# Splitting the negated row maxima before they are turned, and cutting the value product of eleven attention units in two

## The chip, the cores and the metric

The kernel runs on one core of one Trainium2 chip. The metric is the device time of one execution in microseconds (us), the median of several runs; lower is better. The core has five engines with queues of their own: TensorE (PE, whose weight loads are listed apart as PEld), VectorE (DVE), ScalarE (ACT), GpSimd (POOL) and SyncE (SP), which here only starts transfers.

## The reference

Two transformer layers over 2048 tokens of width 256. Layer 0 is a modulated layer norm, attention with 16 heads of width 16 over all 2048 tokens, and a feed-forward part with a shared expert and 8 routed ones of which each token takes two; layer 1 is a linear attention with a ReLU and a linear layer with binarised weights. The change touches only the attention of layer 0:

```python
def _L0_attn_ref(x, Wq, bq, Wk, bk, Wv, bv):
    B, N, D, H = (8, 128, 256, 16)
    d = D // H
    Bn, Nn, Dn = x.shape                       # 1, 2048, 256
    q = (x @ Wq + bq).reshape(Bn, Nn, H, d)
    k = (x @ Wk + bk).reshape(Bn, Nn, H, d)
    v = (x @ Wv + bv).reshape(Bn, Nn, H, d)
    scores = jnp.einsum('bnhd,bmhd->bnmh', q, k) / math.sqrt(d)
    att = jax.nn.softmax(scores, axis=2)
    attval = jnp.einsum('bnmh,bmhd->bnhd', att, v).reshape(Bn, Nn, Dn)
    return attval + x
```

## The kernel before

The attention is worked in 16 units (`NU`), each of four heads (`G`) and 512 queries (`CH`). The softmax subtracts the exact row maximum, so a unit needs the maxima of its 4 x 512 rows before its first score. Every unit runs through 16 tiles `t` of 128 keys (`MT`). In the 13 units up to the fourteenth all engines do the same in each tile:

- PE computes the scores of the unit's four heads transposed (keys on partitions, 512 queries in the columns), each into one bank of PSUM: `score(k)`, line 678. Heads 0 and 2 use partitions 0 to 63 of the array, heads 1 and 3 partitions 64 to 127, so that two such products can run side by side. Between them stand the products for the row maxima of the *next* unit (`maxima`, line 654), two pairs per tile, which lie `LEAD` = 5 tiles ahead: from tile 11 on they belong to the unit after the next. At the end of the tile comes `weigh`, line 706: the product of the *previous* tile's probabilities with the values, four heads beside each other in 32 columns of the array each, 512 columns of plain float32, which takes two instructions per head. It accumulates in bank 7 over all 16 tiles.
- ACT takes the exponential of each score bank (line 1180). Scores use banks 4, 5, 6 in turn, and the count starts anew in every unit; a score waits until the exponential that last read its bank is done, and the first score of a unit waits for all exponentials of the unit before.
- DVE reduces each pair of maxima products (line 1399), banks 0 to 3.

The maxima take this way to the next unit (functions `negative_max`, `turn_max`, `split_max`, `store_max`). After the pair of tile 10, DVE reduces them to `nmx` (128 query rows x 16 columns) and turns them in 32 x 32 blocks into `nmT`. POOL splits that into a part rounded to float32r and the rest (`nmp`, two pieces). SP then starts 16 transfers (`store_max`, line 394), for two halves of the partitions, two parts and four groups of 32 queries, of 1 KB each, into two rows below the queries in `qst`; the key rows opposite to them are ones, so that the score product subtracts the maximum by itself. The first score of a unit waits for all 16 (`nm_in`).

SP's order in a unit is written out by hand: zero blocks of a buffer, the queries of a later unit (`load_q`, line 382), 16 transfers that bring the attention's output back by heads (`move_attention`, line 404), then `store_max`. POOL's order: `gate_attention`, `split_max`, `add_attention`, with preparations for the feed-forward part between them. DVE turns the output of a finished unit (`leave_output`) in tile 1 of the next.

Units fourteen to sixteen differ: the sixteenth has no maxima left to find and uses four score banks (4, 5, 6, 3); beside the last two units PE transposes and multiplies for the router (`turn1`, `logits`, line 781), fed by POOL (`input_rest`, line 2111).

Of the kernel before, what the change touches and what calls it, by code (L numbers as in the profile page):

```python
# [22 lines left out]
G = 4  # L23
# [45 lines left out]
MAX_LOADS = 2 * NM * NQ  # L69


def build(nc, x_in, wq, bq, wk, bk, wv, bv, routerT, gate_w, up_w, down_w, sg_w, sg_b, su_w, su_b,
# [18 lines left out]
    with ctx:  # L91
# [21 lines left out]
        nmp = new("nmp", [P, NM, QD], F32R)  # L113
# [225 lines left out]
        def _(sp):  # L339
# [46 lines left out]
            def store_max(slot, halves=range(2)):  # L386

                for b in halves:
                    for m in range(NM):
                        row = HALF * b + KR + m  # L390
                        rows = qst[row:row + 1, slot, :, :].bitcast(F32).rearrange("p k (j n) -> p (k j) n", j=TPC)
                        for q in range(NQ):
                            at_ = QD * q + MI // 2 * b
                            sp.dma_start(rows[:, :, QD * q:QD * (q + 1)],
                                         nmp[at_:at_ + MI // 2, m, :].bitcast(F32)).then_inc(nm_in, 16)
# [70 lines left out]
            sp.wait_ge(nm_s, 1)  # L466
# [5 lines left out]
            for v in range(2, G):  # L472
                load_q(v, 0)
                sp.wait_ge(q_in, 16 * LOADS * (v + 1))
                if v >= G - 1:
                    move_attention(v - G + 1)
                sp.wait_ge(nm_s, v)
                store_max(v - 1)
                sp.wait_ge(nm_in, 16 * MAX_LOADS * v)
            for v in range(G, NU):  # L480
# [7 lines left out]
                sp.wait_ge(nm_s, v)  # L488
# [12 lines left out]
            sp.wait_ge(nm_s, NU)  # L501
# [49 lines left out]
        def _(pe):  # L551
# [106 lines left out]
            def unit(u, g, ahead, first=False, beside=None, banks=(4, 5, 6)):  # L658

                pe.wait_ge(nm_in, (u + 1) * (16 * MAX_LOADS))  # L660
                for t in range(MT):
# [8 lines left out]
                    def score(k):  # L670
                        n = G * t + k
                        bank = banks[n % len(banks)]
                        if n >= len(banks):
                            pe.wait_ge(p_s, u * (G * MT) + n - len(banks) + 1)
                        elif n == 0 and not first:
                            pe.wait_ge(p_s, u * (G * MT))
# [27 lines left out]
            def weigh(g, t):  # L704
# [3 lines left out]
                last.then_inc(pv_s, 1)  # L708

# [43 lines left out]
            for u in range(1, NU - 3):  # L753
                unit(u, u % NG, 2)
# [350 lines left out]
        def _(act):  # L1105
# [66 lines left out]
            def unit(u, first, ahead, exps={}, banks=(4, 5, 6)):  # L1172
                for t in range(MT):
                    if t in exps:
                        router_exp(exps[t])
                    for k in range(G):
# [3 lines left out]
                        nc.scalar.activation(prob[:, t % 2, k, :], ps[:, banks[(G * t + k) % len(banks)], :], ACT.Exp,  # L1180
# [122 lines left out]
        def _(dve):  # L1303
# [8 lines left out]
            for b_sb in (bg, bu, nmx):  # L1312
                last = nc.vector.memset(b_sb[:], 0.0)
# [87 lines left out]
            def negative_max(v):  # L1401
                dve.wait_ge(mx_read, (v + 1) * (2 * MI))
                nc.vector.tensor_reduce(nmx[:, 0:MI], mxp[:], AX.X, ALU.max, negate=True).then_inc(nmx_s, 1)

            def turn_max(v):
# [19 lines left out]
            def unit(u, first, ahead, beside=None):  # L1425
                for t in range(MT):
# [5 lines left out]
                    if run:  # L1432
                        for p in range(2):
                            reduce_pair(i, p, v * (2 * MI) + 2 * i + p)
                    if t + LEAD == MI - 1 and ahead >= 1:
                        negative_max(u + 1)
                        turn_max(u + 1)
# [15 lines left out]
            dve.wait_ge(bias0, 1)  # L1453
            turn_max(0)
            for i in range(LEAD):
                for p in range(2):
                    reduce_pair(i, p, 2 * MI + 2 * i + p)
            unit(0, True, 2)
# [463 lines left out]
        def _(pool):  # L1922
# [332 lines left out]
```

## Time and profile before

| | us |
|---|---|
| runs before | 1067.28, 1059.07, 1060.94 |
| median | 1060.94 |
| the profiled execution, own time | 1071.35 |
| its span, first to last instruction | 1069.6 |
| PE busy | 993.9 (93%) |
| DVE busy | 843.3 (79%) |
| ACT busy | 659.0 (62%) |
| POOL busy | 309.4 (29%) |

The profiled execution is one execution with the profiler on; its span leaves 1.75 us of its own time outside. The units of the attention fill it from 107.9 us (first score) to 803 us. PE is counted busy from a matmul's start to its modelled end, so a busy PE may still have stretches in which the array streams nothing. PEld is the weight load ahead of each matmul; times in square brackets are idle time of that row's engine ahead of an instruction, and what ended it.

### The profile page before, as it was taken

The page shows a single profiled execution, that of the slowest core. Times are in us where ns is not written, and L with a number is a line of the kernel's source. Part 1 is how long each engine was busy: PE and PEld are TensorE (multiplying, and loading weights), DVE is VectorE, ACT ScalarE, POOL GpSimd, SP SyncE. Part 2 cuts the span into 40 slices and gives each one's busy share as a digit, 9 for nine tenths or more (in the row PEclk, how much of TensorE's full clock was granted, in tenths as well). Part 3 has the DMA queues.
Part 4 walks back from the last instruction along what each step waited for, and adds up shares of the span by engine and source line. Part 5 has one row for each costly group of instructions (what it writes and reads, how often), then busy time and mean ns, then how long its engine had stood idle before and what let it go on. Part 6 is the DMA issues. An engine that isn't in the chain of part 4 may idle for free. (4 is left out here: it accounts for less than half of the span.)

```text
span 1069.6 us, 16676 instructions
## 1 busy us (share of the span) xinstructions
PE 993.9 (93%) x5692; PEld 505.5 (47%) x5692; DVE 843.3 (79%) x1161; ACT 659.0 (62%) x1317; POOL 309.4 (29%) x348
## 2 busy tenths in 40 slices
PE   4998999999999999999999999999889879999867
PEld 3452433333333343333333333333347767898646
DVE  6577799889999999999999989996455674566786
ACT  2413677777777777777777777777664324455312
POOL 3284965000000041000000000015644831036553
PEclk9989699999999999999999999999889889999798
DMA  5798300006101101101011011020001215336211
GB/s 173 226 154 104 122 16 7 19 4 187 38 6 41 36 6 39 27 16 38 5 40 36 6 40 33 10 65 6 5 3 26 79 54 173 119 120 183 84 40 59
DMA packets 91912, 65.38 MB, mean 61 GB/s; under 512 B 50199, under 2 KB 79735, under 8 KB 91255
## 3 DMA queue, kind: packets, MB, share of 16 engines
q1 hardware_dynamic: 87126, 54.37, 20.7%
q0 software_dynamic: 3072, 8.39, 2.6%
q10 hardware_dynamic: 1632, 1.58, 0.5%
q8 instruction: 47, 0.77, 0.3%
q14 instruction: 35, 0.28, 0.1%
HBM read 34.93 MB, written 26.74 MB: 58 GB/s over the span
## 5 line engine op out<-in xcount | busy, mean ns | idle before, releaser
L1180 ACT ACTIVATE prob<-ps 128x512 f32<-128x512 f32 x1024 | 528.7, 603 | 168.6 <-PE ps L678 168.6
L1399 DVE TENSOR_REDUCE mxp<-ps 128x2 f32<-128x1024 f32 x480 | 564.5, 1219 | 62.5 <-PE ps L654 59.5
L678 PE MATMUL ps<-qst,kst 50*128 50x512 f32 x1024 | 370.6, 457 | 14.8 <-DMA qst<-nmp 12.6
L678 PEld LDWEIGHTS ps<-qst,kst 50*128 50x128 f32 x1024 | 170.3, 190 | 333.5 <-ACT prob L1180 279.7
L654 PE MATMUL ps<-kst,qst 48*128 48x512 f32 x960 | 291.1, 452 | 2.3 <-DVE mxp L1399 2.3
L706 PE MATMUL ps<-prob,vp 128*32 128x512 f32 x2048 | 279.0, 618 | 0.0
L654 PEld LDWEIGHTS ps<-kst,qst 48*128 48x128 f32 x960 | 119.5, 188 | 27.5 <-DVE mxp L1399 13.1
L2023 POOL TENSOR_TENSOR att_u<-o_x,rec 128x256 f32<-128x256 f32 x16 | 9.9, 621 | 237.0 <-DVE rec L1423 236.8
L1965 POOL CAST nmp<-nmT 128x32 fp32r<-128x32 f32 x16 | 3.4, 210 | 256.3 <-DVE nmT L1410 232.0
L706 PEld LDWEIGHTS ps<-prob,vp 128*32 128x32 f32 x2048 | 40.6, 108 | 65.5 <-ACT prob L1180 45.5
L1448 DVE TENSOR_REDUCE mxp<-ps 128x2 f32<-128x1024 f32 x32 | 39.2, 1226 | 18.0 <-PE ps L731 18.0
L1662 DVE TENSOR_TENSOR hdt<-ps,sgt 128x176 f32<-128x176 f32 x46 | 15.7, 340 | 42.0 <-ACT sgt L1235 36.9
L2184 POOL DMA_INDIRECT yg<-y_slots,slots x32 | 31.9, 998 | 32.3 <-DMA y_slots<-ysb 15.0
L1235 ACT ACTIVATE sgt<-ps 128x176 f32<-128x176 f32 x46 | 14.6, 318 | 41.5 <-PE ps L916 41.5
L916 PE MATMUL ps<-gu_hi,th 128*128 x92 | 34.6, 376 | 2.1 <-DVE tl L1655 1.1
L1342 DVE TENSOR_SCALAR xh<-x,mv,rs 128x256 f32<-128x256 f32 x56 | 24.9, 507 | 12.9 <-POOL rs L1945 12.7
L942 PE MATMUL ps<-d_hi,hh 88*128 x92 | 30.0, 326 | 1.8 <-DVE hl L1666 1.8
L1256 ACT ACTIVATE hTc<-ps,mcol 128x512 f32<-128x512 f32 x12 | 8.9, 775 | 34.9 <-PE ps L759 34.9
L916 PE MATMUL ps<-gu_hi,tl 128*128 x92 | 30.0, 326 | 0.0
L916 PE MATMUL ps<-gu_lo,th 128*128 x92 | 30.0, 326 | 0.0
L2154 POOL DMA_INDIRECT x_slots<-h_tmA,slots x24 | 26.8, 1115 | 7.2 <-issue 6.3
L1210 ACT ACTIVATE hid_hi<-hid 128x512 fp32r<-128x512 f32 (+1 forms) x12 | 7.6, 632 | 33.3 <-DVE hid L1644 33.3
(259 smaller groups left out, 1214.0 us busy)
## 6 DMA issues: line engine op xcount, KB each, us to landing
qst<-q_parts SPq DMA_DIRECT2D x96, 64.0 KB, 2.6
xg<-x_slots SPq DMA_DIRECT2D x46, 128.0 KB, 2.2
y_slots<-ysb SPq DMA_DIRECT2D x46, 128.0 KB
x_slots<-zero SPq DMA_DIRECT2D x10, 512.0 KB, 3.1
kst<-k_parts SPq DMA_DIRECT2D x18, 256.0 KB, 11.9
k_parts<-parts SPq DMA_DIRECT2D x8, 512.0 KB, 4.1
q_parts<-parts SPq DMA_DIRECT2D x8, 512.0 KB, 4.9
qst<-nmp SPq DMA_DIRECT2D x256, 1.0 KB
```

The costliest lines, as they stand in the source:

```text
L654: last = nc.tensor.matmul(ps[:, 2 * p + b, :], qst[rows, g, a, P * j:P * (j + 1)], kst[rows, GP * g + a, CH * m:CH * (m + 1)], start=True, ...
L678: nc.tensor.matmul(ps[:, bank, :], kst[rows, GP * g + k // 2, P * t:P * (t + 1)], qst[rows, g, k // 2, :], start=True, stop=True).then_inc ...
L706: last = nc.tensor.matmul(ps[VW * k:VW * (k + 1), 7, :], vp[:, g, t, k, :], prob[:, t % 2, k, :], start=t == 0, stop=t == MT - 1)
L916: last = nc.tensor.matmul(ps[:, 2 + i % 2, 0:2 * I], a[:, i % 2, k, :], b[:].rearrange("p e k n i -> p (e k n i)")[:, bass.ds(e * GW + k * ...
L942: last = nc.tensor.matmul(ps[:, 6, 0:D], a[:, i % 2, n, :], b[:].rearrange("p e n d -> p (e n d)")[:, bass.ds(e * (2 * D) + n * D, D)], st ...
L1180: nc.scalar.activation(prob[:, t % 2, k, :], ps[:, banks[(G * t + k) % len(banks)], :], ACT.Exp, scale=DH ** -0.5).then_inc(p_s, 1)
L1342: nc.vector.tensor_scalar(dst, x_cols(t), mean, rs, ALU.subtract, ALU.mult).then_inc(xh_s, 1)
L1399: nc.vector.tensor_reduce(own, ps[:, 2 * p:2 * p + 2, :], AX.X, ALU.max).then_inc(mx_read, 1)
L1448: nc.vector.tensor_reduce(own, ps[:, 2 * p:2 * p + 2, :], AX.X, ALU.max).then_inc(mx_read, 1)
L1662: nc.vector.tensor_tensor(hdt[:, i % 2, :], ps[:, 2 + i % 2, I:2 * I], sgt[:, i % 2, :], ALU.mult).then_inc(hdt_s, 1)
L2154: nc.gpsimd.indirect_dma_start(x_slots[part], bass.IndirectOffsetOnAxis(ap=slots[:, PARTS[part][0] + t, k:k + 1], axis=0), h_tm[part][:, t ...
L2184: nc.gpsimd.indirect_dma_start(yg[:, m % YG, :], None, y_slots[part], bass.IndirectOffsetOnAxis(ap=slots[:, TPC * d + j, k:k + 1], axis=0) ...
```

## The change

Three things are altered.

First, the maxima. POOL now splits `nmx` before it is turned: it writes the rounded part and the rest beside each other into one tile of 32 columns, in the order half, part, index. DVE turns that tile, one reduction later than before (after the first pair of tile 11; in the fifteenth unit at once), and waits for POOL ahead of it. SP waits for DVE, not for POOL, and each transfer takes both parts: 16 partitions to two rows, 2 KB, 8 transfers in all.

Second, the score banks. With three banks, the turn 4, 5, 6 runs on over the units (64 scores are no multiple of 3), and the first score of a unit waits like any other for the exponential three before it.

Third, the value product. In units three to thirteen (`u` = 2 to 12), tiles 2 to 15, `weigh` is done in two halves of 256 columns: the first between `score(1)` and `score(2)`, the second after `score(3)`.

```diff
-MAX_LOADS = 2 * NM * NQ
+MAX_LOADS = 2 * NQ
...
-                    for m in range(NM):
-                        row = HALF * b + KR + m
-                        rows = qst[row:row + 1, slot, :, :].bitcast(F32).rearrange("p k (j n) -> p (k j) n", j=TPC)
-                        for q in range(NQ):
-                            at_ = QD * q + MI // 2 * b
-                            sp.dma_start(rows[:, :, QD * q:QD * (q + 1)],
-                                         nmp[at_:at_ + MI // 2, m, :].bitcast(F32)).then_inc(nm_in, 16)
+                    row = HALF * b + KR
+                    rows = qst[row:row + NM, slot, :, :].bitcast(F32).rearrange("p k (j n) -> p (k j) n", j=TPC)
+                    for q in range(NQ):
+                        at_ = QD * q + MI * b
+                        sp.dma_start(rows[:, :, QD * q:QD * (q + 1)], nmT[at_:at_ + MI, :]).then_inc(nm_in, 16)
...
-                sp.wait_ge(nm_s, v)
+                sp.wait_ge(nmT_s, v)
                 store_max(v - 1)
...
                     def score(k):
                         n = G * t + k
-                        bank = banks[n % len(banks)]
-                        if n >= len(banks):
-                            pe.wait_ge(p_s, u * (G * MT) + n - len(banks) + 1)
+                        done = u * (G * MT) + n
+                        bank = banks[(done if len(banks) == 3 else n) % len(banks)]
+                        if len(banks) == 3 and done >= 3:
+                            pe.wait_ge(p_s, done - 2)
+                        elif n >= len(banks):
+                            pe.wait_ge(p_s, done - len(banks) + 1)
                         elif n == 0 and not first:
-                            pe.wait_ge(p_s, u * (G * MT))
+                            pe.wait_ge(p_s, done)
...
                     score(1)
+                    if t in halved:
+                        pe.wait_ge(p_s, u * (G * MT) + G * t)
+                        weigh_half(g if t else (g - 1) % NG, (t - 1) % MT, 0)
                     score(2)
                     next_maxima(1)
                     score(3)
-                    weigh_before()
+                    if t in halved:
+                        weigh_half(g if t else (g - 1) % NG, (t - 1) % MT, 1).then_inc(pv_s, 1)
+                    else:
+                        weigh_before()
...
+            def weigh_half(g, t, half):
+                cols = slice(CH // 2 * half, CH // 2 * (half + 1))
+                for k in range(G):
+                    last = nc.tensor.matmul(ps[VW * k:VW * (k + 1), 7, cols], vp[:, g, t, k, :], prob[:, t % 2, k, cols],
+                                            start=False, stop=False, skip_group_check=True)
+                return last
...
-                unit(u, u % NG, 2)
+                unit(u, u % NG, 2, halved=range(2, MT) if u >= 2 else ())
...
             def turn_max(v):
-                dve.wait_ge(nmx_s, v + 1)
-                if not isinstance(v, int) or v:
-                    dve.wait_ge(nm_s, v)
-                nc.vector.transpose(nmT[:], nmx[:]).then_inc(nmT_s, 1)
+                dve.wait_ge(nm_s, v + 1)
+                if v:
+                    dve.wait_ge(nm_in, v * (16 * MAX_LOADS))
+                nc.vector.transpose(nmT[:], nmp[:].bitcast(F32)).then_inc(nmT_s, 1)
...
                             reduce_pair(i, p, v * (2 * MI) + 2 * i + p)
+                            if i == 0 and p == 0:
+                                turn_max(v - 1)
...
             def split_max(v):
-                pool.wait_ge(nmT_s, v + 1)
-                pool.wait_ge(nm_in, v * (16 * MAX_LOADS))
-                nc.gpsimd.tensor_copy(nmp[:, 0, :], nmT[:]).then_inc(nm_step, 1)
+                split = nmp[:].rearrange("p (b m i) -> p b m i", b=2, m=NM)
+                src = nmx[:, 0:MI].rearrange("p (b i) -> p b i", b=2)
+                pool.wait_ge(nmx_s, v + 1)
+                if v:
+                    pool.wait_ge(nmT_s, v)
+                nc.gpsimd.tensor_copy(split[:, :, 0, :], src).then_inc(nm_step, 1)
                 pool.wait_ge(nm_step, v + 1)
-                nc.gpsimd.tensor_tensor(nmp[:, 1, :], nmT[:], nmp[:, 0, :].bitcast(F32), ALU.subtract).then_inc(nm_s, 1)
+                nc.gpsimd.tensor_tensor(split[:, :, 1, :], src, split[:, :, 0, :].bitcast(F32), ALU.subtract).then_inc(nm_s, 1)
```

ACT's exponentials follow the new turn of the banks, and the fill of `nmx` with zeros at the start is dropped.

## Rows read from the trace of the kernel before

**Rows 1.** Busy times by stretch: us, PE, PEld, DVE, ACT, POOL, PEclk (granted clock), DMA share, GB/s.
```profile
205.00:239.80 34.80, 34.32 (x212) 13.20 (x209) 32.01 (x30) 27.20 (x53) 2.56 (x5) 1.00 0.05 5
109.00:124.00 15.00, 15.00 (x60) 6.61 (x58) 9.36 (x9) 8.57 (x17) 13.62 (x17) 0.50 0.49 167
```

**Rows 2.** Timeline of one tile of the seventh unit: start us, us, engine, line, operation.
```profile
401.98 1.06 PE L706 MATMUL ps<-prob,vp 128*32 128x512 f32 x8
...
402.28 1.22 DVE L1399 TENSOR_REDUCE mxp<-ps 128x2 f32<-128x1024 f32 x1
...
402.43 0.61 PE L706 MATMUL ps<-prob,vp 128*32 128x512 f32 x4
...
402.97 0.50 PE L678 MATMUL ps<-qst,kst 50*128 50x512 f32 x1
...
403.51 2.07 ACT L1180 ACTIVATE prob<-ps 128x512 f32<-128x512 f32 x4 [0.54 <-PE ps L678]
...
403.75 2.36 DVE L1399 TENSOR_REDUCE mxp<-ps 128x2 f32<-128x1024 f32 x2 [0.26 <-PE ps L654]
404.16 0.18 PEld L678 LDWEIGHTS ps<-qst,kst 50*128 50x128 f32 x1 [0.42 <-ACT prob L1180]
...
404.58 0.16 PEld L706 LDWEIGHTS ps<-prob,vp 128*32 128x32 f32 x8 [0.24 <-ACT prob L1180]
```

**Rows 3.** Timeline of PE: an unhindered tile of the sixteenth unit, four banks, no maxima.
```profile
764.11 0.73 PE L678 MATMUL ps<-qst,kst 50*128 50x512 f32 x4
764.77 1.07 PE L706 MATMUL ps<-prob,vp 128*32 128x512 f32 x8
765.76 1.50 PE L678 MATMUL ps<-qst,kst 50*128 50x512 f32 x4
```

**Rows 4.** Timeline of PE before the units: plain float32 products of 512 and 256 columns.
```profile
45.20 1.13 PE L563 MATMUL ps<-wmod_sb,cb 128*128 128x512 f32 x2
46.26 0.49 PE L731 MATMUL ps<-kst,qst 48*128 48x512 f32 x2
...
65.44 1.13 PE L617 MATMUL ps<-wv_sb,hT 128*128 128x256 f32 x4
66.50 0.50 PE L731 MATMUL ps<-kst,qst 48*128 48x512 f32 x2
```

**Rows 5.** Waits of PE (us in total, times, longest); POOL's split among the page's groups.
```profile
PE ps L678 <- DMA qst<-nmp: 12.6, 16, 3.9
...
L1965 POOL CAST nmp<-nmT 128x32 fp32r<-128x32 f32 x16 | 3.4, 210 | 256.3 <-DVE nmT L1410 232.0
```

**Rows 6.** Timelines of DVE and SP: the maxima's way to the eighth unit.
```profile
396.10 3.66 DVE L1399 TENSOR_REDUCE mxp<-ps 128x2 f32<-128x1024 f32 x3
...
396.81 10.83 SPq L394 DMA_DIRECT2D qst<-nmp  x16
...
418.87 10.35 SPq L404 DMA_DIRECT2D att_t<-att_u  x16
```

**Rows 7.** Timeline of PE: the end of the seventh unit and the eighth's first score.
```profile
407.20 1.06 PE L706 MATMUL ps<-prob,vp 128*32 128x512 f32 x8
408.73 0.50 PE L678 MATMUL ps<-qst,kst 50*128 50x512 f32 x1 [0.47 <-DMA qst<-nmp]
```

**Rows 8.** Timelines of SP and PE: the start of the sixteenth unit and the router's second product.
```profile
741.00 10.81 SPq L394 DMA_DIRECT2D qst<-nmp  x16
...
752.90 1.22 PE L678 MATMUL ps<-qst,kst 50*128 50x512 f32 x4 [3.86 <-DMA qst<-nmp]
...
782.96 0.27 PE L781 MATMUL ps<-rw_hi,hT_hi 128*128 128x8 f32 x1 [1.62 <-POOL hT_lo L2111]
```

**Rows 9.** Timeline of PE: short products, one load each.
```profile
763.81 0.25 PE L781 MATMUL ps<-rw_lo,hT_hi 128*128 128x8 f32 x1
763.92 0.25 PE L781 MATMUL ps<-rw_hi,hT_lo 128*128 128x8 f32 x1
...
813.81 0.55 PE L855 MATMUL ps<-chosen,ones_bf 128*128 128x96 bf16 x12
```

More of the change, by code:

```diff
@@ L112, in build @@
         nmx, nmT = new("nmx", [P, QD]), new("nmT", [P, QD])
-        nmp = new("nmp", [P, NM, QD], F32R)
+        nmp = new("nmp", [P, QD], F32R)
         rec = new("rec", [P, MI])
@@ L465, in _ @@
             key_ones(1)
-            sp.wait_ge(nm_s, 1)
+            sp.wait_ge(nmT_s, 1)
             sp.wait_ge(q_in, 16 * LOADS * 2)
@@ L487, in _ @@
                 move_attention(v - G + 1)
-                sp.wait_ge(nm_s, v)
+                sp.wait_ge(nmT_s, v)
                 store_max((v - 1) % NG)
@@ L500, in _ @@
             move_attention(NU - 3)
-            sp.wait_ge(nm_s, NU)
+            sp.wait_ge(nmT_s, NU)
             store_max(NG - 1)
@@ L656, in maxima, with unit @@
                 last.then_inc(mx_ps, 1)
-            def unit(u, g, ahead, first=False, beside=None, banks=(4, 5, 6)):
+            def unit(u, g, ahead, first=False, beside=None, banks=(4, 5, 6), halved=()):
                 pe.wait_ge(nm_in, (u + 1) * (16 * MAX_LOADS))
@@ L1179, in unit @@
                             act.wait_ge(pv_s, u * MT + t - 1)
-                        nc.scalar.activation(prob[:, t % 2, k, :], ps[:, banks[(G * t + k) % len(banks)], :], ACT.Exp,
+                        nc.scalar.activation(prob[:, t % 2, k, :], ps[:, banks[((u * MT if len(banks) == 3 else 0) * G + G * t + k) % len(banks)], :], ACT.Exp,
                                              scale=DH ** -0.5).then_inc(p_s, 1)
@@ L1310, in then @@
                 dve.wait_ge(rows_step, steps[0])
-            for b_sb in (bg, bu, nmx):
+            for b_sb in (bg, bu):
                 last = nc.vector.memset(b_sb[:], 0.0)
@@ L1403, in negative_max @@
                 nc.vector.tensor_reduce(nmx[:, 0:MI], mxp[:], AX.X, ALU.max, negate=True).then_inc(nmx_s, 1)
+                dve.wait_ge(nmx_s, v + 1)
             def turn_max(v):
-                dve.wait_ge(nmx_s, v + 1)
-                if not isinstance(v, int) or v:
-                    dve.wait_ge(nm_s, v)
-                nc.vector.transpose(nmT[:], nmx[:]).then_inc(nmT_s, 1)
+                dve.wait_ge(nm_s, v + 1)
+                if v:
+                    dve.wait_ge(nm_in, v * (16 * MAX_LOADS))
+                nc.vector.transpose(nmT[:], nmp[:].bitcast(F32)).then_inc(nmT_s, 1)
             def leave_output(u):
@@ L1434, in unit @@
                             reduce_pair(i, p, v * (2 * MI) + 2 * i + p)
+                            if i == 0 and p == 0:
+                                turn_max(v - 1)
                     if t + LEAD == MI - 1 and ahead >= 1:
                         negative_max(u + 1)
-                        turn_max(u + 1)
+                        if ahead == 1:
+                            turn_max(u + 1)
                     if t == 2 and not first:
@@ L1452, in _ @@
             negative_max(0)
-            dve.wait_ge(bias0, 1)
-            turn_max(0)
             for i in range(LEAD):
@@ L1457, in _ @@
                     reduce_pair(i, p, 2 * MI + 2 * i + p)
+                    if i == 0 and p == 0:
+                        turn_max(0)
             unit(0, True, 2)
```

## The prediction

> **What bounds the kernel now.** I read the busy times by stretch first. In a stretch of units PE counts 34.32 of 34.80 us, DVE 32.01, ACT 27.20 [rows 1], with the granted clock at 1.00, the upper of TensorE's two levels (2.4 GHz). So PE seems full, yet its busy time runs to modelled ends; the timeline of one tile says what it waits for. The value product starts at 401.98 and again at 404.58, so a tile takes 2.60 us [rows 2]. Followed back: first score 402.97, its exponential starts on ACT 403.51, the fourth score, which needs that exponential's bank, loads at 404.16 after 0.42 us of idle, the value product follows 0.42 later and holds PE for 0.99 until the next first score (401.98 to 402.97). The loop is score, exponential, fourth score, value product: 1.19 + 0.42 + 0.99 = 2.60. PE does other work in the 1.19, but runs out of it before the bank comes free, and then does the fourth score alone.
>
> That PE could go faster shows in the sixteenth unit, where a fourth bank takes the wait away: four scores, paired on the two halves of the array, occupy PE for 0.66 (764.11 to 764.77) and the value product for 0.99 (to 765.76) [rows 3]. DVE needs 2.36 for a tile's two reductions back to back [rows 2], a start every 1.14 when nothing is awaited (2.36 less the 1.22 of one alone), so 2.28 a tile.
>
> The second loss is between units. The seventh unit's last value product starts at 407.20, PE would be free at 408.19, and the next score starts at 408.73; its row names the maxima's transfers [rows 7]. In the list of waits these cost PE 12.6 us in 16 places, the longest 3.9 [rows 5], that at the sixteenth unit [rows 8].
>
> **The change part by part: the halves.** The order becomes scores 0 and 1 with one pair of maxima, half, scores 2 and 3 with the other pair, half. Four products on the two halves of the array cost 0.66 [rows 3] (there scores alone; with maxima among them they are the same shape but for two rows). A half: the two groups of instructions of a full value product start 0.45 apart (401.98, 402.43), so 0.99 is 2 x 0.45 and 0.09 of load and fill [rows 2]. That halving the columns halves the streaming is shown by plain float32 products of another line: two instructions of 512 columns take 1.06 (45.20 to 46.26), four of 256 take 1.06 (65.44 to 66.50) [rows 4]. So a half is 0.45 + 0.09 = 0.54; I take 0.56, as eight more weight loads may show a little. Its bounds are 0.50 (nothing fixed) and 0.99 (no cheaper than the whole); rows 4 put it near the lower. The tile: 2 x 0.66 + 2 x 0.56 = 2.44, against 2.60 a gain of 0.16. There are 11 units x 14 tiles = 154: 24.6 us.
>
> Does anything hold the tile longer? The wait for the previous tile's fourth exponential now stands ahead of the first half, with scores 2 and 3, the second pair of maxima and so DVE's second reduction queued behind it on PE. ACT's four take 2.07 [rows 2]; with score 2 at 0.66 + 0.56 = 1.22 of the tile, 0.54 to ACT's start and two exponentials (0.50 + 0.60), the fourth ends at 2.86, that is 0.42 into the next tile, 0.24 before the half needs it. That cover of 0.24 is the thinnest; without it PE stands still for what is missing. The fourth score's bank is free at 1.19 and wanted after 1.22. DVE gets its second pair about 0.7 later than now and still has 2.44 for 2.28; its whole load is 32.01/34.80 of a 41.7 us unit, 38.4, against the new 2 x 2.60 + 14 x 2.44 = 39.4. So DVE is next in line, 1.0 a unit behind: were PE faster than I think, 11 us more could come, no further.
>
> The Trainium skill speaks against further switching between layouts of the array: TensorEngine Tiling (Array Packing), Key Properties, says that a change of tiling mode drains TensorE. Two switches more per tile show in my sum as 0.13 for the second half's own load and fill and about 0.2 for a second start of the scores; a full drain on top, by an estimate as long as that start, would leave nothing of the 0.16.
>
> **The maxima.** Each transfer costs SP 0.68 (10.83 for 16) [rows 6], and 8 take 5.4. They carry 2 KB instead of 1; the attention's transfers of 8 KB cost 10.35 for 16, 0.65 each [rows 6], so size doesn't raise it. Against that DVE turns later: after the reduction that starts at 396.10, 1.22 on, plus by estimate 0.2 for the turn and 0.3 for the signal to SP (POOL's operation of the same size takes 0.21 [rows 5]), the first transfer starts near 397.9 instead of 396.81. Last one issued 403.3, landed 1.1 later (as before: 396.81 + 10.83 = 407.64, score at 408.73) at 404.4. PE wants it at 408.19, or 407.4 with five faster tiles: 3.0 of slack, and the wait goes. What is late next is PE itself: with the banks turning on, a unit's first score no longer waits for all exponentials of the one before, of which the last would end 0.42 into its tile. Without that edit the halves would pay 0.42 at 11 starts.
>
> The added wait is DVE's for POOL's split; behind it stand the unit's remaining reductions, then PE's maxima, then PE's scores. POOL sat idle 256.3 us ahead of its 16 splits, and an operation of the split takes 0.21 [rows 5]; two of them fit into the one reduction (1.22) that DVE does meanwhile, so I cost it at nothing. The fill of `nmx` with zeros is off the path.
>
> At the sixteenth unit SP is held by the attention's return until 741.00 [rows 8]; 8 transfers end at 746.4, landed 747.5, PE is free at 752.90 - 3.86 = 749.04. The 3.86 goes. What is late next there is the router's second product, which already waits 1.62 for POOL [rows 8]. If POOL's work stood still, the 3.86 would come back there; but it hangs on a weight load that SP starts behind the fifteenth unit's transfers, and moves up with them. Bounds 0 and 3.9, taken whole, since that load stands behind them in SP's order.
>
> All 16 waits: 12.6 us, bounds 8.7 and 13.
>
> **Sum.** 24.6 + 12.6 = 37.2. Against the profiled execution's own time: 1071.35 - 37.2 = 1034. This execution lies 10.4 above the median; among other things it has 15 us at half the granted clock at the first unit's start [rows 1], which the change doesn't address. Against the median: 1060.94 - 37.2 = 1023.7. I forecast 1024.
>
> **The rivals.** *The halves earn nothing*: each costs 0.08 more than I think (0.64), from the drain or because the cover of 0.24 isn't there. Only the 12.6 stays: 1048. For it: the two switches; against: rows 3 hold a switch either way and give 0.66 and 0.99.
>
> *PE can't take instructions that fast* (the one that ends slower). A tile has 16 loads and 16 products now, 24 and 24 then: 48 in 2.44, one per 51 ns. Short products with a load each come every 0.11 (763.81, 763.92), 55 ns per instruction [rows 9]. If that is how fast PE takes any instruction, the tile is 48 x 0.055 = 2.64, the halves cost 6 and the time is 1054. It decides from 2.60 + 12.6/154 = 2.68, 56 ns; at 60 ns the tile is 2.88 and the time 1060.94 + 43.1 - 12.6 = 1091. Against: twelve pairs of another line take 0.55, 23 ns per instruction [rows 9], though a burst may have been queued ahead. TensorE: Matmul & The Clock Gate, section "Wait — 56ns, not 53.3ns?", of the Trainium skill has 62 ns per MATMUL for a sequencer without hardware decode. Counted for products alone that is, by an estimate, 1.49 a tile and no bound; for loads as well 2.98 and 1107.
>
> *The transfers don't get shorter*: a piece of two rows costs twice, 8 x 1.3 = 10.4, and starts 1.1 later. The wait of 12.6 stays and grows by 0.7 at 15 starts: 1060.94 - 24.6 + 10 = 1046; with tiles faster by 0.8 ahead of it, 12 more, 1058.
>
> **How the numbers follow.** Chances: forecast 0.68, with 1010 to 1036 (DVE's floor at the one end, half of the halves' gain at the other); halves earn nothing 0.13; instructions at 55 ns 0.05, slower than 56 ns 0.07; transfers 0.04; below 1010 0.03. From 1008 to 1050 holds a good 0.8. A measurement of this kernel tells about 1% (10.6 us) from no change: faster by over 1% (below 1050.3) 0.68 + 0.13 + 0.03 = 0.84, within 1% 0.09, slower 0.07.
>
> **What would show it.** Right: tiles of 2.44 from first score to first score in units three to thirteen, two value products of some 0.56 in each, no idle time ahead of the fourth score; no wait for transfers at a unit's start, SP's block 5.4 long and beginning 1.1 later; DVE idle under 0.1 a tile. Wrong: idle time on PEld ahead of the first half that ends with ACT (the cover), scores that start late after it without a wait (drain, or the rate of instructions), DVE waiting for POOL at line 1410's place, transfers over 1 us each. A change of granted clock within the units would upset all of it.

## The result and the profile after

| | before | after |
|---|---|---|
| median, us | 1065.15 (10 runs, 1054.66 to 1074.44) | 1037.6 (10 runs, 1031.23 to 1041.84) |
| profiled execution, own time | 1071.35 | 1038.14 |
| its span, mean granted clock | 1069.6, 0.957 | 1036.4, 0.956 |
| PE busy in the span | 993.9 | 972.2 |
| DVE busy in the span | 843.3 | 864.3 |

The ratio is 0.9761, 95% interval 0.9723 to 0.9799: faster by 25.5 us of 1065 (21.4 to 29.5). The forecast was 37.2 us of gain and 1024; the time lies 13.6 above that, inside the range of 1008 to 1050.

Busy times by stretch (columns as in [rows 1]), for a unit with halves and for the fifteenth unit:

```profile
391.60:431.50 39.90, 39.90 (x370) 14.85 (x370) 39.52 (x37) 34.48 (x65) 3.92 (x12) 1.00 0.12 28
672.90:721.70 48.80, 46.49 (x243) 16.08 (x240) 43.14 (x39) 33.08 (x64) 25.20 (x10) 0.83 0.14 26
```

The first is 39.9 us long where its like before took 42.3 (first scores at 408.73 and, 16 tiles on, 451.03). The second is the surprise: 48.9 us, and before it took 46.2.

One halved tile, the answer to [rows 2]:

```profile
403.65 11.15 DVE L1413 TENSOR_REDUCE mxp<-ps 128x2 f32<-128x1024 f32 x9
...
409.07 0.50 PE L679 MATMUL ps<-qst,kst 50*128 50x512 f32 x1
409.08 0.73 PE L652 MATMUL ps<-kst,qst 48*128 48x512 f32 x2
...
409.75 0.64 PE L720 MATMUL ps<-prob,vp 128*32 128x256 f32 x8
410.31 0.18 PEld L679 LDWEIGHTS ps<-qst,kst 50*128 50x128 f32 x1 [0.41 <-ACT prob L1194]
410.32 0.50 PE L679 MATMUL ps<-qst,kst 50*128 50x512 f32 x1
...
410.99 0.64 PE L720 MATMUL ps<-prob,vp 128*32 128x256 f32 x8
411.55 0.18 PEld L679 LDWEIGHTS ps<-qst,kst 50*128 50x128 f32 x1 [0.41 <-ACT prob L1194]
```

Two scores with their maxima hold PE from 409.07 to 409.75, a half from 409.75 to 410.32; then the same again. Over the 154 halved tiles the mean is 0.671 for the scores with their maxima and 0.570 for a half. The tile takes 2.48 from first score to first score (409.07 to 411.55). The 0.41 in brackets is idle time of the weight loads, not of the array: PE's own rows follow each other without a bracket. DVE's nine reductions stand back to back, one start in 1.24 ((11.15 - 1.22) / 8), which is PE's pace.

The boundary between units, the answer to [rows 5] to [rows 7]. First PE's list of waits for the maxima's transfers (total, times, longest), then PE at the start of the ninth unit, then DVE and SP in the seventh:

```profile
PE ps L679 <- DMA qst<-nmT: 4.1, 1, 4.1
```
```profile
430.83 0.64 PE L720 MATMUL ps<-prob,vp 128*32 128x256 f32 x8
431.40 0.49 PE L679 MATMUL ps<-qst,kst 50*128 50x512 f32 x1
```
```profile
379.86 0.22 DVE L1417 TENSOR_REDUCE nmx<-mxp 128x16 f32<-128x64 f32 x1
380.11 1.23 DVE L1413 TENSOR_REDUCE mxp<-ps 128x2 f32<-128x1024 f32 x1
381.25 0.20 DVE L1425 STREAM_TRANSPOSE nmT<-nmp 128x32 f32<-128x32 f32 x1
```
```profile
381.48 5.26 SPq L393 DMA_DIRECT2D qst<-nmT  x8
```

Of the 16 waits one is left, that of the very first score, which has nothing ahead of it. The ninth unit's first score starts 0.57 behind the half, with no bracket. DVE's transpose shows no wait for POOL, and eight transfers cost SP 5.26, 0.66 each. They are issued by 386.74, 4.7 ahead of the next unit's first score (391.46).

The fifteenth unit's end. DVE, then POOL, then PE (DVE's first row also repeats the new wait for POOL, 0.65, the only place where it shows):

```profile
702.95 0.21 DVE L1425 STREAM_TRANSPOSE nmT<-nmp 128x32 f32<-128x32 f32 x1 [0.65 <-POOL nmp L1988]
...
706.78 13.85 DVE L1356 TENSOR_SCALAR xh<-x,mv,rs 128x256 f32<-128x256 f32 x4 [1.58 <-POOL rs L1963]
721.84 0.81 DVE L1491 TENSOR_SCALAR hT_hi<-ps,mcol 128x512 fp32r<-128x512 f32 x1 [1.21 <-PE ps L773]
```
```profile
680.98 8.96 POOL L2086 TENSOR_TENSOR d_raw<-d_raw,rows 88x4096 f32<-88x4096 f32 x1 [19.01 <-DMA d_raw<-down_w]
...
706.82 0.73 POOL L2055 TENSOR_TENSOR x<-x,att_t 128x256 f32<-128x256 f32 x1
707.62 3.59 POOL L2113 CAST d_hi<-d_raw 88x4096 fp32r<-88x4096 f32 x1
711.29 8.86 POOL L2115 TENSOR_TENSOR d_lo<-d_raw,d_hi 88x4096 fp32r<-88x4096 f32 x1
```
```profile
718.14 1.93 PE L713 MATMUL ps<-prob,vp 128*32 128x512 f32 x8
720.68 1.12 PE L773 MATMUL ps<-ident,xh 128*128 128x128 f32 x4 [0.61 <-DVE xh L1356]
```

The same place before, DVE and POOL:

```profile
740.02 1.38 DVE L1342 TENSOR_SCALAR xh<-x,mv,rs 128x256 f32<-128x256 f32 x4 [1.58 <-POOL rs L1945]
```
```profile
719.62 8.99 POOL L2065 TENSOR_TENSOR d_raw<-d_raw,rows 88x4096 f32<-88x4096 f32 x1 [24.02 <-DMA d_raw<-down_w]
...
742.27 0.74 POOL L2034 TENSOR_TENSOR x<-x,att_t 128x256 f32<-128x256 f32 x1 [2.29 <-PE ps L678]
743.08 3.59 POOL L2092 CAST d_hi<-d_raw 88x4096 fp32r<-88x4096 f32 x1
```

`xh` holds the normalised rows for the router, four DVE operations on 256 columns. Before, they took 1.38 and were done at 741.40, and POOL's rounding of the down weights (`d_hi`, `d_lo`) began at 743.08. Now the rounding starts 0.84 behind the first of them, and the four take 13.85, to 720.63, half a microsecond behind the end of `d_lo` (720.15). Why did POOL come earlier? Counted from the unit's start (706.71 before, 672.85 now), the scaling of `d_raw` began at 12.9 before and at 8.1 now: its load stands behind the maxima's transfers in SP's order, and those are 5.5 us shorter. So POOL's later steps, and the attention's return, came earlier too. SP's rows of that return, before and now:

```profile
730.15 10.80 SPq L404 DMA_DIRECT2D att_t<-att_u  x16
```
```profile
691.47 10.31 SPq L402 DMA_DIRECT2D att_t<-att_u  x16
```

The return starts 23.4 behind the unit's first score before and 18.6 behind it now. The 2.29 for which POOL stood still at line 2034 went with it: POOL waited there for the last of these transfers, issued by 740.95 (the bracket names PE, which POOL's next operation also has to wait for), and `xh` ran meanwhile. `xh` itself starts 0.6 later in its unit than before (33.9 behind the first score against 33.3), behind DVE's new wait of 0.65. PE's transposes for the router (line 773) wait for `xh`, and the sixteenth unit's first score stands behind them.

The unit lengths (from first score to first score) make a ledger between the two profiled executions, 33.2 us apart:

- Halved tiles: 154 x (2.6076 - 2.4803) = 19.6, the mean lengths of tiles 2 to 14 of these units before and of the halved tiles now.
- Boundaries. Units three to thirteen are 466.94 - 439.34 = 27.6 shorter together; less the 19.6 and 1.2 for a stretch at half clock that the thirteenth had before (622.8), 6.8. The second unit is 0.9 shorter, the fourteenth 0.5, the first's last tile 0.5. Together 8.7.
- The fifteenth unit, with the sixteenth's start: 46.19 to 48.88, -2.7.
- The rest, 7.6, is not shown to come from the change: 1.5 ahead of the first score, 2.9 in the first unit, mostly at half clock, the 1.2 (it may belong to the change, as the wait of 1.1 ahead of it was one of those that went), and 2.0 behind the sixteenth unit's start.

19.6 + 8.7 - 2.7 = 25.6, and the ratio gives 25.5. That the two agree to a tenth is luck: the interval of the ratio is 8 us wide, and what to leave in the rest is a choice.

### The profile page after: what moved, and what is told of

Same layout as the page of the kernel before. It is cut to its first block, busy times and chain, and to the rows that moved or that the text cites. A ratio compares the mean times of both kernels' runs of the same rounds, so it can differ in the third digit from the quotient of the medians.

```text
span 1036.4 us, 19024 instructions
## 1 busy us (share of the span) xinstructions
PE 972.2 (94%) x6924; PEld 487.7 (47%) x6924; DVE 864.3 (83%) x1160; ACT 674.6 (65%) x1317; POOL 308.6 (30%) x348
## 3 DMA queue, kind: packets, MB, share of 16 engines
q1 hardware_dynamic: 85334, 54.36, 21.4%
## 4 chain that ended last, share of the span: by engine, by line
PE 80%; DVE 7%; POOL 4%; issue 4%; DMA 2%; ACT 1%; SPq 1%; ACTq 0%; DVEq 0%; POOLq 0%
PE ps L679 22%; PE ps L720 17%; PE ps L652 11%; PE ps L713 8%; PE ps L930 4%; PE ps L587 2%; PE ps L956 2%; DVE xh L1356 2%; PE ps L615 2%; PE ps L832 1%; PE ps L745 1%; PE ps L1020 1%; DMA x<-x 1%; PE ps L561 1%; DMA qst<-nmT 1%
## 5 line engine op out<-in xcount | busy, mean ns | idle before, releaser
L1194 ACT ACTIVATE prob<-ps 128x512 f32<-128x512 f32 x1024 | 544.7, 599 | 126.6 <-PE ps L679 114.1
L1413 DVE TENSOR_REDUCE mxp<-ps 128x2 f32<-128x1024 f32 x480 | 576.2, 1220 | 23.3 <-PE ps L652 18.5
L652 PE MATMUL ps<-kst,qst 48*128 48x512 f32 x960 | 328.4, 452 | 2.2 <-DVE mxp L1413 2.2
L679 PEld LDWEIGHTS ps<-qst,kst 50*128 50x128 f32 x1024 | 159.7, 190 | 256.0 <-ACT prob L1194 225.2
L720 PE MATMUL ps<-prob,vp 128*32 128x256 f32 x2464 | 196.9, 391 | 0.0
L652 PEld LDWEIGHTS ps<-kst,qst 48*128 48x128 f32 x960 | 130.7, 186 | 15.9 <-DVE mxp L1413 7.9
L713 PE MATMUL ps<-prob,vp 128*32 128x512 f32 x816 | 116.5, 645 | 0.0
L720 PEld LDWEIGHTS ps<-prob,vp 128*32 128x32 f32 x2464 | 48.5, 108 | 113.6 <-issue 60.8
L1466 DVE TENSOR_REDUCE mxp<-ps 128x2 f32<-128x1024 f32 x32 | 39.2, 1226 | 14.9 <-PE ps L745 14.9
L1356 DVE TENSOR_SCALAR xh<-x,mv,rs 128x256 f32<-128x256 f32 x56 | 37.4, 729 | 12.6 <-POOL rs L1963 12.5
L713 PEld LDWEIGHTS ps<-prob,vp 128*32 128x32 f32 x816 | 16.4, 110 | 28.6 <-ACT prob L1194 18.0
```

Of the source, the lines that this page charges most:

```text
L652: last = nc.tensor.matmul(ps[:, 2 * p + b, :], qst[rows, g, a, P * j:P * (j + 1)], kst[rows, GP * g + a, CH * m:CH * (m + 1)], start=True, ...
L679: nc.tensor.matmul(ps[:, bank, :], kst[rows, GP * g + k // 2, P * t:P * (t + 1)], qst[rows, g, k // 2, :], start=True, stop=True).then_inc ...
L713: last = nc.tensor.matmul(ps[VW * k:VW * (k + 1), 7, :], vp[:, g, t, k, :], prob[:, t % 2, k, :], start=t == 0, stop=t == MT - 1)
L720: last = nc.tensor.matmul(ps[VW * k:VW * (k + 1), 7, cols], vp[:, g, t, k, :], prob[:, t % 2, k, cols], start=False, stop=False, skip_grou ...
L1194: nc.scalar.activation(prob[:, t % 2, k, :], ps[:, banks[((u * MT if len(banks) == 3 else 0) * G + G * t + k) % len(banks)], :], ACT.Exp, ...
L1356: nc.vector.tensor_scalar(dst, x_cols(t), mean, rs, ALU.subtract, ALU.mult).then_inc(xh_s, 1)
```

## The experiments

All were timed in five rounds beside the kernel before. E1 to E4 share one set of its runs (median 1063.97), E5 to E8 another (1064.76), the last three a third (1067.77).

**E1: the halves alone.** The kernel before, with the banks turning on and the halves (`weigh_half`) as in the change; `negative_max`, `turn_max`, `split_max` and `store_max` stay as they were:

```diff
-                unit(u, u % NG, 2)
+                unit(u, u % NG, 2, halved=range(2, MT) if u >= 2 else ())
```

> The kernel before with the running turn of the banks and the halves in units three to thirteen, but with the maxima on their old way (split after the turn, 16 transfers). My theory: the two gains are not independent; tiles of 2.48 us as in the changed kernel bring 154 x 0.124 = 19.1, but the maxima's way keeps its length while the five tiles that cover it get shorter by 5 x 0.12 = 0.6, so the wait at eleven unit starts grows from about 0.5 to 1.1 and the gain is about 12, ratio to the kernel before 0.988. Rival: the wait doesn't grow, since the transfers start as early as the tiles do; then 19, ratio 0.982.

Measured: 1.0119 [1.0078, 1.0160], median 1079.34: slower, where a gain was expected. The profiled execution is the slowest of the six (1085.35; the lowest 1066.99), so I read its pattern and not its length. The fifth unit's start, PE, and the stretches around it:

```profile
278.47 0.64 PE L722 MATMUL ps<-prob,vp 128*32 128x256 f32 x8
280.84 0.50 PE L681 MATMUL ps<-qst,kst 50*128 50x512 f32 x1 [1.73 <-DMA qst<-nmp]
```
```profile
266.80:280.80 14.00, 12.31 (x120) 4.44 (x120) 12.87 (x13) 11.08 (x21) 1.19 (x3) 1.00 0.02 3
280.80:288.60 7.80, 7.76 (x34) 2.84 (x34) 5.43 (x5) 4.15 (x8) 0.00 (x0) 0.56 0.39 118
```

The tiles are as fast as in the whole change, 2.48. But the maxima's way is as long as before and the unit shorter, so the wait at its end grows: 20.8 us in 15 places, where 8.7 stood before without the sixteenth unit's. And behind most of these waits, though not behind the longest (2.09, ahead of the thirteenth unit), the granted clock falls: 0.56 in the stretch after the wait of 1.73, that is mostly the lower level (1.2 GHz), and the two tiles there take 3.76 and 3.97 instead of 2.61. The two edits therefore don't add: the halves cost 12.7 us when the transfers are left as they were. One line of this profile bears on the other question, DVE in the fifteenth unit:

```profile
756.67 1.38 DVE L1358 TENSOR_SCALAR xh<-x,mv,rs 128x256 f32<-128x256 f32 x4 [1.58 <-POOL rs L1961]
```

With the transfers on their old way `xh` takes 1.38 as before: it is the maxima's part of the change that brings POOL beside it.

**E2: the maxima alone.** The changed kernel without halves:

```diff
-                unit(u, u % NG, 2, halved=range(2, MT) if u >= 2 else ())
+                unit(u, u % NG, 2)
```

> The changed kernel without the halves (all value products whole). My theory: tiles stay at 2.60, the wait for transfers at the unit starts is gone as in the changed kernel, gain about 12.6, ratio 0.988. Rival, that the changed kernel's loss at the fifteenth unit (granted clock at half for 20 us) belongs to the new way of the maxima, since PE reaches that unit's end without the stall at its close: gain of 6 or less, ratio 0.994, and the half clock shows in the fifteenth unit here too.

Measured: 0.9926 [0.9896, 0.9955], 7.9 us. In units two to fifteen the tiles take 2.60 to 2.61 but for two, the boundaries are free of waits, and the fifteenth unit lasts 48.84 with a last tile of 9.75. Boundaries less that unit give 8.7 - 2.7 = 6.0 by the ledger. The expected 12.6 had taken the sixteenth unit's 3.9 as a gain. A unit of it:

```profile
391.60:431.50 39.90, 39.90 (x248) 15.67 (x245) 36.99 (x33) 31.30 (x61) 2.76 (x9) 1.00 0.12 28
```

DVE stands at 36.99 of 39.90 here and at 39.52 in the same stretch with halves: the halves use up what DVE had left. What the halves are worth by times, from E2's ratio and that of the change, is 17.6 us, beside 19.6 by the tiles.

**E3: the banks start anew in each unit**, as before, with the waits and the exponential's bank that belong to it; the rest as changed:

```diff
-                        bank = banks[(done if len(banks) == 3 else n) % len(banks)]
+                        bank = banks[n % len(banks)]
```

> The changed kernel with the old turn of the banks (starts anew in every unit, the first score waits for all exponentials of the unit before). My theory: the last exponential ends 0.4 us into the next tile, so the eleven unit starts behind halved tiles pay 0.4 each: 4 to 5 us more than the changed kernel, ratio 0.980 to the kernel before. Rival: the pause is made up in the unit's first two tiles, which are whole and wait for ACT anyway: no difference, 0.976.

Measured: 0.9835 [0.9808, 0.9863]. In the profile each halved unit's last tile takes 3.01 instead of 2.48 and the next unit's first one 2.58 instead of 2.61. PE's first score has this bracket, 11 times, each behind a unit with halves:

```profile
435.44 0.64 PE L717 MATMUL ps<-prob,vp 128*32 128x256 f32 x8
436.54 0.47 PE L676 MATMUL ps<-qst,kst 50*128 50x512 f32 x1 [0.46 <-ACT prob L1191]
```

So the restart costs 11 x 0.5 = 5.5 us with halves (by the two ratios 7.9, with intervals that allow both). The prediction had 0.42 for each.

**E4: full tiles to the end of the fifteenth unit.** In the profile of after the clock fell to half in that unit's last tiles (0.83 in the stretch above), where PE has no more maxima to find. Here products whose results nobody reads stand in their place; the outputs are the same:

```diff
                         if run:
                             maxima(vg, i, p, pairs + p)
+                        elif ahead == 1:
+                            pe.wait_ge(mx_read, NU * (2 * MI) - 1)
+                            for b in range(2):
+                                rows = slice(HALF * b, HALF * b + KR)
+                                nc.tensor.matmul(ps[:, b, :], qst[rows, g, 0, 0:P], kst[rows, GP * g, 0:CH], start=True, stop=True)
```

> The changed kernel with idle products in the fifteenth unit's tiles 11 to 15, where no maxima are left to find: four products per tile of the maxima's shape into two free banks that nobody reads. My theory: the granted clock falls to half there because PE has little to stream between scores; with the products it stays at the upper level, tiles stay at 2.6 instead of 4.07 and the sixteenth unit starts at the upper level too: 5 to 8 us less than the changed kernel, ratio 0.970. Rival: the clock falls for another reason, or the products cost what they save: 0.976 or more.

Measured: 0.9736 [0.9713, 0.9758], within the interval of the change itself, where 5 to 8 us less had been expected. The tail's tiles now take 2.60 and the clock stays up, and yet the unit lasts 48.88 as before, since PE waits at its end:

```profile
722.14 1.12 PE L778 MATMUL ps<-ident,xh 128*128 128x128 f32 x4 [6.08 <-DVE xh L1361]
```

So the clock is not what makes this unit long; `xh` is. With the tail at half clock the same wait reads 0.61, as PE then comes late itself. That the added products are what keeps the clock up is not shown: E2, E3, E6 and the changed kernel's second profile have tail tiles of 2.60 to 2.61 without them, up to the last one.

**E5: the early split with 16 transfers.** Everything as changed, but each part in a transfer of its own again:

```diff
-                    rows = qst[row:row + NM, slot, :, :].bitcast(F32).rearrange("p k (j n) -> p (k j) n", j=TPC)
...
-                        at_ = QD * q + MI * b
-                        sp.dma_start(rows[:, :, QD * q:QD * (q + 1)], nmT[at_:at_ + MI, :]).then_inc(nm_in, 16)
+                    for m in range(NM):
+                        row = HALF * b + KR + m
+                        rows = qst[row:row + 1, slot, :, :].bitcast(F32).rearrange("p k (j n) -> p (k j) n", j=TPC)
...
+                            at_ = QD * q + MI * b + MI // 2 * m
+                            sp.dma_start(rows[:, :, QD * q:QD * (q + 1)], nmT[at_:at_ + MI // 2, :]).then_inc(nm_in, 16)
```

> The changed kernel with the split ahead of the turn as it is, but each part moved by itself: 16 transfers of 1 KB again. My theory: the eight transfers are what removes the wait, the early split alone starts them 1.2 us later; with 16 the wait at eleven unit starts is 0.5 + 0.6 + 1.2 = 2.3 us each and the clock falls behind most of them as in the kernel with the halves alone (about 2.6 each): some 45 us more than the changed kernel, ratio 1.02. Rival: the number of transfers matters little, as most of the 10.8 us are hidden: 0.98 to 0.985.

Measured: 1.0255 [1.0205, 1.0304], slower by 27 us, as the theory had it. PE's waits, and SP and PE at the eighth unit's start:

```profile
PE ps L680 <- DMA qst<-nmT: 35.3, 16, 6.3
```
```profile
400.42 11.60 SPq L394 DMA_DIRECT2D qst<-nmT  x16
```
```profile
413.11 0.79 PE L680 MATMUL ps<-qst,kst 50*128 50x512 f32 x1 [2.65 <-DMA qst<-nmT]
413.12 1.21 PE L653 MATMUL ps<-kst,qst 48*128 48x512 f32 x2
```

SP's block ends at 412.02, 1.09 ahead of the score. The wait is 2.65, and the products behind it run at half clock (a pair of maxima 1.21 instead of 0.73). Eight transfers instead of sixteen are what the change lives on.

**E6: POOL waits for `xh`.** The collision undone by one wait ahead of the rounding:

```diff
                 pool.wait_ge(sc_ps, G * MT * (NU - NG + 2))
+                pool.wait_ge(xh_s, TPC * (ln(1, 0) + 1))
                 nc.gpsimd.tensor_copy(d_hi[:], d_raw[:]).then_inc(down_s, 1)
```

> The changed kernel with one wait more: POOL starts the rounding of the down weights (12.5 us in two operations, d_hi and d_lo) only when DVE has normalised the first tokens of the second norm (xh). My theory: the sixteenth unit starts late because the shorter way of the maxima lets POOL begin that rounding about 5 us earlier in the fifteenth unit, on top of xh, whose four operations then take 13.8 us instead of 1.4, each ending with one of POOL's; PE waits for xh, and its clock falls. With the wait xh is done in 1.4, the fifteenth unit lasts 42.4 instead of 48.9: 6 us less than the changed kernel, ratio 0.970. Rival, that the granted clock alone makes the loss: unit fifteen stays near 48, ratio 0.976.

Measured: 0.9730 [0.9687, 0.9773], median 1034.67. DVE, then POOL:

```profile
706.84 1.90 DVE L1356 TENSOR_SCALAR xh<-x,mv,rs 128x256 f32<-128x256 f32 x4 [1.58 <-POOL rs L1963]
```
```profile
706.88 0.73 POOL L2055 TENSOR_TENSOR x<-x,att_t 128x256 f32<-128x256 f32 x1
708.90 3.59 POOL L2114 CAST d_hi<-d_raw 88x4096 fp32r<-88x4096 f32 x1 [1.29 <-DVE xh L1356]
```

The four operations take 1.90 again, 0.5 over the 1.38 of before, with one POOL operation of 0.73 still beside them. The fifteenth unit takes 42.29 instead of 48.88. The spans of the two profiled executions differ by 6.9 (1029.5 against 1036.4), the medians by 2.9 only. A part is given back at once: PE now waits 3.2 us in the sixteenth unit for POOL's `hT_lo`, which stands behind the later `d_lo`, where it waited 1.4, and that unit's first three tiles take 12.5 instead of 11.0. (In the second profile of E6, further down, these are 0.8 and 11.0.)

**E7 and E8: more halves.** E7 adds to E6 the halves in the first, second, fourteenth and fifteenth unit (tiles 2 to 15); E8 adds to E7 the products of E4, whose results nobody reads:

```diff
-            unit(0, 0, 2, first=True)
+            unit(0, 0, 2, first=True, halved=range(2, MT))
...
-                unit(u, u % NG, 2, halved=range(2, MT) if u >= 2 else ())
+                unit(u, u % NG, 2, halved=range(2, MT))
...
-            unit(NU - 3, 1, 2)
+            unit(NU - 3, 1, 2, halved=range(2, MT))
```

> The changed kernel with POOL's wait and with halves in units one to fifteen. My theory: 56 tiles more at 0.124 less, 6.9 us, on top of what the wait alone brings: ratio 0.963 to 0.964. Rival: the units outside the eleven are bound otherwise (POOL's residual in the first two, the router beside the fifteenth) and keep their length: as with the wait alone.

> The same with the idle products in the tail of the fifteenth unit. My theory: with xh no longer late the tail is what lets the granted clock fall, by up to 1.5 us a tile over two to five tiles and at the sixteenth unit's start; with the products it holds: 3 to 6 us less than without them, ratio 0.959. Rival: the clock falls in the sixteenth unit anyway and gives the time back: no difference.

Measured: 0.9678 [0.9632, 0.9724] and 0.9681 [0.9638, 0.9724], medians 1029.46 and 1027.57. The second and fourteenth units go from 41.7 to 39.9, 1.8 for 14 tiles each, 0.127 a tile, as in the other units. E8 was expected lower than E7 and can't be told from it. In E7's profile the clock stays up in the thin tail, whose tiles take 2.18 to 2.21, and the fifteenth unit lasts 39.30; with E8's products it lasts 40.53. So in that execution there was no fall of the clock to prevent, and the products cost 1.2. In both, PE's wait for `hT_lo` grows to 4.5 and 4.6 us, and the sixteenth unit's first three tiles take 16.1 and 13.9.

**The last three, beside each other**: the changed kernel again, E6 again, E8 again.

> The changed kernel once more, so that it shares the runs of the kernel before with the version that makes POOL wait for the normalised rows. Both theories: a ratio near 0.976, as measured at first (0.9723 to 0.9799). In its profile the fifteenth unit should again last near 48.9 us with one normalisation group of near 13.9 us on DVE, if that collision is no accident of one execution.

> The same order in POOL as in the earlier run that made it wait, now beside the changed kernel itself. Theory (the collision on DVE is the whole loss at the sixteenth unit's start, and nothing takes its place): 6.6 us under the changed kernel, the 48.88 - 42.29 of the fifteenth units in the two profiles, so 0.006 less in the ratio. Rival (part is given back behind it: the sixteenth unit's third tile took 8.43 instead of 5.19 us there, as POOL's rounding now ends later): some 3 us, as the medians of the two separate measurements differ (1037.6 and 1034.7).

> POOL waits, the second, fourteenth and fifteenth unit also do the value product in two halves (the first unit too, from its third tile on), and in the tail of the fifteenth unit idle products whose results nobody reads stand in the place of the maxima; the outputs are the same. Theory: by the unit lengths of its first profile (42.24 + 39.94 + 39.93 + 40.53 against 43.49 + 41.73 + 41.71 + 42.29) 6.6 us under the version that only makes POOL wait, 0.006 of the ratio. Rival: what PE gains there comes back in the sixteenth unit, as the second halves did in the first measurement (1027.6 against 1029.5 without the idle products, both with spreads of 14 us): about 4 us.

| | ratio | median (range), us | fifteenth unit | from the sixteenth unit's start to the end |
|---|---|---|---|---|
| changed | 0.9735 [0.9690, 0.9780] | 1036.66 (1034.48 to 1039.78) | 48.88 | 308.1 |
| E6 again | 0.9724 [0.9680, 0.9769] | 1035.73 (1033.73 to 1038.98) | 45.24 | 310.9 |
| E8 again | 0.9666 [0.9620, 0.9713] | 1029.96 (1025.93 to 1033.16) | 40.53 | 317.7 |

The collision is no accident: 13.84 us for the four operations in the changed kernel again, and PE's wait is this line, as in E4:

```profile
723.61 1.12 PE L773 MATMUL ps<-ident,xh 128*128 128x128 f32 x4 [6.07 <-DVE xh L1356]
```

E6 again has `xh` in 1.89, but this time PE itself was late at the unit's end:

```profile
714.77 1.94 PE L713 MATMUL ps<-prob,vp 128*32 128x512 f32 x8
...
720.70 1.12 PE L773 MATMUL ps<-ident,xh 128*128 128x128 f32 x4
```

The value product takes twice its time: the granted clock had fallen in the thin tail, so the unit saves 3.6 and not 6.6. E8, whose tail has full tiles, keeps 40.53 in both its profiles. Of what E6 saves in the unit, 0.9 us shows in the medians. As both ranges are 5 wide, that speaks against the theory's 6.6 and can't be told from the rival's 3, nor from nothing. The last column shows why it can't be settled by profiles either: for one and the same changed kernel it was 314.7 in the first profile and 308.1 in this one. E8 beats both kernels: 6.7 us under the changed one beside it, the ranges apart, and 6.6 had been expected against E6 (5.8 measured). E7, which is E8 without the products, was not run again beside it.

## Why the prediction was right in sign and 12 too high

- *What bounds the kernel.* Right. The bank wait inside the tile and the transfers between units were the two losses, and both went: no bracket is left on a score inside a halved unit, and one wait of 16.
- *The halves: the term 154 x 0.16 = 24.6 was mis-sized*; it measured 154 x 0.127 = 19.6. Each of the four pieces is 0.01 longer than forecast: the scores with their maxima 0.671 against the 0.66 of [rows 3], where four scores had stood for two scores and two maxima, and the half 0.570 against 0.56. That makes the tile 0.04 longer than 2.44, 6.2 us over 154 tiles; the tile before was 2.608 and not 2.60, which gives 1.2 back. Together 5.0 us of the 37.2.
- *What holds the tile longer.* The cover of 0.24 held: no wait for an exponential inside the tile. The floor by DVE was put at 2.28 a tile from a start every 1.14. Where DVE works off a backlog after its side work it starts every 1.19 (four reductions in 4.78, from 395.14), so the floor is 2.38, and the tile lies 0.1 above it.
- *Layout switches.* A halved tile holds two switches more, and its four pieces add up to 2.48, 0.04 over the forecast. The Trainium skill's rule in TensorEngine Tiling (Array Packing), Key Properties, that a change of tiling mode drains TensorE, is not contradicted; what the drain costs on top of a piece's own start is at most that 0.04 for all of the tile's switches, and not the 0.2 that I had weighed.
- *The maxima at the other boundaries.* Right in sum: 8.7 forecast (12.6 less 3.9), 8.7 measured by the unit lengths. One wait in it, the 0.9 of the very first score, did not go; it is 4.1 now. The transfers cost 0.66 each with twice the bytes, SP's block 5.26 to 5.27. The wait of DVE for POOL costs nothing inside the units and 0.65 once.
- *The sixteenth unit: the step that failed.* "The 3.86 goes", "Bounds 0 and 3.9, taken whole". The transfers' wait did go, but the fifteenth unit grew by 2.7, so the step was 6.6 wrong and its bound of zero too high. I had written that POOL's work "moves up with" the transfers, and took it for a help. I asked only whom POOL's work must serve, and not beside what it would then run. The last tile takes 9.75 to 9.81 without the halves (E2), without the running banks (E3) and with a full tail (E4), E1 has `xh` at 1.38 with the maxima's part taken out, and E6 takes it away by POOL's wait alone: shown for the unit's length. How much of it reaches the end of the kernel stays open: 2.9 us between the medians the first time and 0.9 the second, and PE's longer wait for `hT_lo` is one place where it is given back.
- *The sum.* 37.2 - 5.0 - 6.6 = 25.6. The terms were added as if each could stand alone. They can't: E1 loses 12.7 us, E2 gains 7.9, together they gain 25.5.
- *The base.* The median of three runs, 1060.94, was 4.2 below that of ten; a forecast with the true gain would have read 1035 from it.
- *The rivals.* That the halves earn nothing: no, 19.6. That PE can't take instructions fast enough: no; 24 loads and 24 products pass in 2.48, 52 ns each, for 14 tiles on end, so 55 ns is no limit. That the transfers don't get shorter: E5 made it so and gave 1092 by its ratio on the 1065.15, not 1046 to 1058: the waits are near what was priced (35.3, where 12.6 and 10 to 22 more had been reckoned; 6.3 of them stand ahead of the very first score), but the clock falls behind them, and that price was missing.

The Trainium skill has a rule for the step that failed, on the page SBUF — State Buffer, section Who interferes with whom. VectorE in one of its 2-port modes and GpSimd use one port pair in turn, each for a whole instruction, and which of them began decides who stands still; `tensor_scalar` is named among the operations that can enter such a mode. The trace agrees on the length of the stop: the first three of the four `xh` operations take 0.92, 3.74 and 9.03, and each ends 0.15 behind the POOL operation of 0.73, 3.59 and 8.86 beside it; the fourth, with nothing beside it, takes 0.40. On who stands still it bears the rule out less well: the first and the third are recorded as starting 0.04 and 0.01 ahead of POOL's operation, and it was DVE that stood still all the same. The same section of the Trainium skill has `tensor_reduce` never contending on trn2, and that agrees: in E7's second unit POOL is busy for 20.46 of 40.00 us, and the tiles, which DVE's reductions all but fill, keep their 2.48.

## What to carry to other kernels

When a change shortens a block in a hand-written queue, list everything behind it and ask of each item what it will now run beside, not only who waits for it: here a POOL rounding slid under four short DVE operations and stretched 1.4 us to 13.9. A wait that looks like pure loss can be what keeps two engines apart, so look at what runs during it before taking it away. Speeding up a stretch whose end waits for a fixed chain can cost more than it brings, since the longer wait mostly took the clock down as well (E1, E5); shorten the chain first or both at once.

## What the runs showed that I had not expected

- A DVE operation of 0.40 us can last as long as the POOL operation beside it: four took 13.85, 13.85 (E4) and 13.84 us, against 1.38 alone and 1.90 beside one POOL operation of 0.73.
- Waits of 1.73 us (E1) and 2.65 us (E5) ahead of a unit were followed by several microseconds at the lower clock, although PE was busy without a break for 37 us ahead of each. In the kernel before, waits of 0.4 to 0.9 were not, and the one of 1.1 was. The length of the wait alone does not decide it: 2.09 ahead of E1's thirteenth unit and 1.81 ahead of E5's sixth left the clock up, and the tiles behind them took 2.60 to 2.61.
- Two executions of one program differ by 6.6 us behind the sixteenth unit's start alone (314.7 and 308.1), which hides gains of a few microseconds made ahead of it.
